# Third layer's attention in a four-layer fusion network: per-sequence products replaced by token tiles with a block-causal table

## What was changed

The attention goes by duos of two 128-token tiles, in a pipeline over the duos: while one duo's queries and values are made, the scores of the duo before it, the transposes of the one before that and the results of a fourth are under way. A tile of 128 queries is multiplied with the 256 keys of its own and the preceding tile, since a sequence spans at most two tiles; the table `mask2` (128 x 17 x 256, loaded from memory) is 0 for the keys of the same sequence up to the query and -1e30 elsewhere. The results come out token-major, so the transposes back are gone. Probabilities aren't normalised: the reciprocal of the row sum is a factor in the addition to `h`. The norm's transposes of the first four duos and the first logits are planned inside the pipeline. A small causal tile at the program's start is gone.

```diff
-        causal = sb("causal", [SEQ, SEQ])
...
+        v2 = carve(TILES * D).rearrange("p (i n) -> p i n", n=D)
+        pr = carve(TILES * 2 * P).rearrange("p (i n) -> p i n", n=2 * P)
+        pT = carve(2 * 4 * P).rearrange("p (r i n) -> p r i n", r=2, i=2)
+        st = carve(3 * TILES).rearrange("p (a i) -> p a i", a=3)
+        cursor[0] = max(cursor[0], HT * TOKENS)
+        mask2 = carve(TILES * 2 * P).rearrange("p (i n) -> p i n", n=2 * P)
...
+        TO_H2 = 3 * DUOS
+        LN2 = {DUOS - 2: range(0, 2), DUOS: range(2, 4), DUOS + 2: range(4, DUOS)}
...
-        for c in range(CHUNKS):
-            for j in range(2):
-                A.plan(("qk", c, j), (sem("qk_kept"), 2 * c + j + 1))
...
-            plan_h("out2", L2A, c)
-            plan_ln_after(L2F, c, 1)
+        for i in range(DUOS + 3):
+            if i < DUOS:
+                A.plan(("qk", i), (sem("qk_kept"), i + 1))
+                A.plan(("v2", i), (sem("v2_kept"), i + 1))
+                step("qkv2", i)
+            if 1 <= i <= DUOS:
+                A.plan(("s2", i - 1), (sem("s2_scaled"), i))
+                step("s2", i - 1)
+            if 2 <= i <= DUOS + 1:
+                A.plan(("pT2", i - 2), (sem("pT2_kept"), i - 1))
+                step("pT2", i - 2)
+            if i >= 3:
+                A.plan(("o2", i - 3), (h_ready, H(L2F, i - 3)))
+                step("o2", i - 3)
+            if i in LN2:
+                plan_ln(L2F, LN2[i], 1)
...
             wait_all(sp, L1F)
+            load(mask2, "mask2", "mask2_loaded")
             for dst, name in ((wq3, "wq3"), (wk3, "wk3"), (wv3, "wv3"), (wo3, "wo3")):
                 load(dst, name, "attn3_loaded")
...
+            def qkv2(d):
+                if d == 0:
+                    pe.wait_ge(sem("joined_kept"), 2)
+                pe.wait_ge(sem("normed"), DUOS * L2A + d + 1)
+                n = DUO_END[d] - 2 * P * d
+                dst = A.wait_free(pe, ("qk", d))
+                for j in range(HALVES):
+                    mm = product(dst[:, j * n:(j + 1) * n], lambda k: wq2[:, k, j * P:(j + 1) * P], lambda k: xn[:, k, duo(d)],
+                                 HALVES)
+                mm.then_inc(sem("qk_done"), 1)
+                dst = A.wait_free(pe, ("v2", d))
+                for i in DUO_TILES[d]:
+                    mm = product(dst[:, (i % 2) * D:(i % 2 + 1) * D], lambda k: xn[:, k, i * P:(i + 1) * P],
+                                 lambda k: wv2[:, k, :], HALVES)
+                mm.then_inc(sem("v2_done"), 1)
+
+            def s2(d):
+                pe.wait_ge(sem("qk_kept"), d + 1)
+                dst = A.wait_free(pe, ("s2", d))
+                for i in DUO_TILES[d]:
+                    k0 = max(i - 1, 0) * P
+                    mm = product(dst[:, (i % 2) * 2 * P:(i % 2 + 1) * 2 * P], lambda k: qk[:, k, i * P:(i + 1) * P],
+                                 lambda k: xn[:, k, k0:k0 + 2 * P], HALVES)
                 mm.then_inc(sem("s2_done"), 1)
...
+            def pT2(d):
+                pe.wait_ge(sem("s2_exp"), d + 1)
+                dst = A.wait_free(pe, ("pT2", d))
+                for i in DUO_TILES[d]:
+                    for k in range(2):
+                        at = (i % 2) * 2 * P + k * P
+                        tr = pe.transpose(dst[:, at:at + P], pr[:, i, k * P:(k + 1) * P], ident[:])
                 tr.then_inc(sem("pT2_done"), 1)
...
+            def o2(d):
+                pe.wait_ge(sem("pT2_kept"), d + 1)
+                pe.wait_ge(sem("v2_kept"), d + 1)
+                dst = A.wait_free(pe, ("o2", d))
+                for i in DUO_TILES[d]:
+                    keys = [i - 1, i] if i else [0]
+                    for k, at in enumerate(keys):
+                        mm = pe.matmul(dst[:, (i % 2) * D:(i % 2 + 1) * D], pT[:, d % 2, i % 2, k * P:(k + 1) * P],
+                                       v2[:, at, :], start=(k == 0), stop=(at == i))
+                mm.then_inc(sem("to_h"), 1)
...
             ln(L2A)
...
+            for i in range(DUOS + 3):
+                if i < DUOS:
+                    n = DUO_END[i] - 2 * P * i
+                    act.wait_ge(sem("qk_done"), i + 1)
+                    copy(qk[:, :, duo(i)], A.at(("qk", i))[:, 0:2 * n].rearrange("p (m n) -> p m n", m=HALVES), "qk_kept")
+                    act.wait_ge(sem("v2_done"), i + 1)
+                    copy(flat(v2, i), A.at(("v2", i))[:, 0:2 * n], "v2_kept")
+                if 1 <= i <= DUOS:
+                    act.wait_ge(sem("s2_shift"), i)
+                    for k in DUO_TILES[i - 1]:
+                        ins = act.activation(pr[:, k], pr[:, k], ACT.Exp, bias=st[:, 1, k:k + 1])
+                    ins.then_inc(sem("s2_exp"), 1)
+                if 2 <= i <= DUOS + 1:
+                    d = i - 2
+                    n = 2 * (DUO_END[d] - 2 * P * d)
+                    act.wait_ge(sem("pT2_done"), d + 1)
+                    if d >= 2:
+                        act.wait_ge(sem("to_h"), TO_H2 + d - 1)
+                    copy(pT[:, d % 2].rearrange("p i n -> p (i n)")[:, 0:n], A.at(("pT2", d))[:, 0:n], "pT2_kept")
+                if i in LN2:
+                    ln(L2F, LN2[i])
...
+            for i in range(DUOS + 3):
+                if 1 <= i <= DUOS:
+                    d = i - 1
+                    ts = slice(DUO_TILES[d][0], DUO_TILES[d][-1] + 1)
+                    n = 2 * P * len(DUO_TILES[d])
+                    dve.wait_ge(sem("s2_done"), d + 1)
+                    if d == 0:
+                        dve.wait_ge(sem("mask2_loaded"), 16)
+                    dve.scalar_tensor_tensor(pr[:, ts].rearrange("p i n -> p (i n)"), A.at(("s2", d))[:, 0:n], float(D) ** -0.5,
+                                             mask2[:, ts].rearrange("p i n -> p (i n)"), ALU.mult, ALU.add).then_inc(
+                        sem("s2_scaled"), 1)
+                    dve.wait_ge(sem("s2_scaled"), d + 1)
+                    link(dve.tensor_reduce(st[:, 0, ts], pr[:, ts], AX_X, ALU.max))
+                    dve.tensor_scalar(st[:, 1, ts], st[:, 0, ts], -1.0, None, ALU.mult).then_inc(sem("s2_shift"), 1)
+                if 2 <= i <= DUOS + 1:
+                    d = i - 2
+                    ts = slice(DUO_TILES[d][0], DUO_TILES[d][-1] + 1)
+                    dve.wait_ge(sem("s2_exp"), d + 1)
+                    link(dve.tensor_reduce(st[:, 0, ts], pr[:, ts], AX_X, ALU.add))
+                    link(dve.reciprocal(st[:, 2, ts], st[:, 0, ts]))
+                if i >= 3:
+                    d = i - 3
+                    to_h[0] += 1
+                    dve.wait_ge(sem("to_h"), to_h[0])
+                    for k in DUO_TILES[d]:
+                        ins = dve.scalar_tensor_tensor(h[:, k], A.at(("o2", d))[:, (k % 2) * D:(k % 2 + 1) * D], st[:, 2, k:k + 1],
+                                                       h[:, k], ALU.mult, ALU.add)
+                    ins.then_inc(h_ready, 1)
+                    stats(L2F, d)
             router(1)
             dense(1, L2F)
...
+def block_causal():
+
+    q = np.arange(TOKENS).reshape(TILES, P, 1)
+    k = np.maximum(np.arange(TILES) - 1, 0).reshape(TILES, 1, 1) * P + np.arange(2 * P)
+    return np.where((q // SEQ == k // SEQ) & (k <= q), 0.0, NEG).astype(np.float32).transpose(1, 0, 2)
```

More of the change, by code:

```diff
@@ L490, in build @@
                 plan_ln_after(L2A, c - 1)
-        VP = [(CHUNK_BATCHES[c] + 1) // 2 for c in range(CHUNKS)]
-        V0 = [sum(VP[:c]) for c in range(CHUNKS + 1)]
-        for c in range(CHUNKS):
-            for j in range(2):
-                A.plan(("qk", c, j), (sem("qk_kept"), 2 * c + j + 1))
[L496 to L506, removed]
-            plan_h("out2", L2A, c)
-            plan_ln_after(L2F, c, 1)
+        for i in range(DUOS + 3):
[14 more added lines that the diff above has]
+                plan_ln(L2F, LN2[i], 1)
         QUADS = EXPERTS // 2
@@ L736, in hT @@
                 if d == 0:
-                    pe.wait_ge(sem("pool_setup"), 5)
+                    pe.wait_ge(sem("pool_setup"), 4)
                 dst = F.wait_free(pe, ("hT", d))
@@ L963, in join @@
                     mm.then_inc(sem("joined"), 1)
-            def qkv2(c):
-                if c == 0:
+            def qkv2(d):
+                if d == 0:
                     pe.wait_ge(sem("joined_kept"), 2)
[L968 to L987, removed]
-                mm.then_inc(sem("s2_done"), 1)
[L990 to L995, removed]
-                tr.then_inc(sem("pT2_done"), 1)
@@ L1094, in _ @@
                      "in1": in1, "par1": par1, "out1": out1, "comp": comp, "f1": f1, "f2": f2, "qkv2": qkv2, "join": join,
-                     "s2": s2, "pT2": pT2, "o2": o2, "out2": out2, "dense": dense, "kv3": kv3, "q3": q3_,
+                     "s2": s2, "pT2": pT2, "o2": o2, "dense": dense, "kv3": kv3, "q3": q3_,
                      "s3": s3, "pT3": pT3_, "pv3": pv3, "out3": out3}
@@ L1154, in _ @@
             act.wait_ge(sem("gate_loaded"), 11 * 16)
```

(30 more changed lines are left out.)

## What the kernel has to compute

```python
def _L2_attn_ref(x, Wq, Wk, Wv, Wo):
    q = jnp.einsum('bse,ek->bsk', x, Wq)
    k = jnp.einsum('bse,ek->bsk', x, Wk)
    v = jnp.einsum('bse,ev->bsv', x, Wv)
    scores = jnp.einsum('bqk,bsk->bqs', q, k)
    S = scores.shape[-1]
    causal_mask = jnp.triu(jnp.ones((S, S), dtype=bool), k=1)
    scores = jnp.where(causal_mask[None], -jnp.inf, scores)
    attn = jax.nn.softmax(scores * Wq.shape[1] ** (-0.5), axis=-1)
    out = jnp.einsum('bqs,bsv->bqv', attn, v)
    return jnp.einsum('bqv,vo->bqo', out, Wo)
...
    h = h + _L1_ffn_ref(_layernorm(h, axis=-1), ...)
    h = h + _L2_attn_ref(_layernorm(h, axis=-1), L2_attn_Wq, L2_attn_Wk, L2_attn_Wv, L2_attn_Wo)
    h = h + _L2_ffn_ref(_layernorm(h, axis=-1), L2_ffn_Wg, L2_ffn_bg, L2_ffn_We, L2_ffn_be)
```

## Baseline

| | |
|---|---|
| median of 3 runs | 1816.94 us (1815.86 to 1817.08) |
| profiled execution | 1818.97 us, of which the span in the profile is 1817.2 us |
| TensorE (PE) busy | 1677.0 us, 92% of the span |
| VectorE (DVE) busy | 799.3 us, 44% |
| ScalarE (ACT) busy | 497.8 us, 27% |
| GpSimd (POOL) busy | 418.8 us, 23% |
| chain that ended last | PE 77%, DVE 11%, POOL 3%, issue 3% |

### Its profile

How to read it: one execution, slowest core, us unless ns; L and a number is a source line. 1 busy time by engine, 2 the same in 40 slices (tenths; PEclk the granted TensorE clock), 3 DMA queues, 4 the chain that set the end, 5 groups by cost and what they waited for, 6 DMA issues and landing times.

```text
span 1817.2 us, 22691 instructions
## 1 busy us (share of the span) xinstructions
PE 1677.0 (92%) x8028; PEld 1165.5 (64%) x8028; DVE 799.3 (44%) x1698; ACT 497.8 (27%) x962; POOL 418.8 (23%) x430
## 2 busy tenths in 40 slices
PE   5877698889899999999999999998999989998999
PEld 4532234438899999999985556776854456667444
DVE  3531688896211111111146740122456646774455
ACT  1243444451222122222226222223200045553000
POOL 0353777780211112111140000000100012321000
PEclk8989889996899999999999989998589999997999
DMA  5233534434446554413130000010000010000000
GB/s 169 64 100 91 126 105 87 98 83 145 153 163 214 201 198 182 154 38 140 42 107 1 1 29 1 1 47 0 1 1 1 1 47 1 1 1 1 12 17 21
DMA packets 59046, 129.17 MB, mean 71 GB/s; under 512 B 10563, under 2 KB 39268, under 8 KB 52388
## 3 DMA queue, kind: packets, MB, share of 16 engines
q1 hardware_dynamic: 54996, 116.96, 20.3%
q0 software_dynamic: 3936, 10.75, 1.8%
HBM read 196.35 MB, written 9.97 MB: 114 GB/s over the span
## 4 chain that ended last, share of the span: by engine, by line
PE 77%; DVE 11%; POOL 3%; issue 3%; ACT 2%; SPq 2%; DMA 2%; DVEq 0%; ACTq 0%; POOLq 0%
PE psum L722 41%; PE psum L1025 13%; PE psum L754 7%; PE psum L817 4%; DVE work L1724 2%; PE psum L732 2%; PE psum L1004 2%; PE psum L933 2%; DVE work L1858 1%; DVE work L1857 1%; SPq L622 1%; POOL work L1949 1%; POOL xn L1927 1%; ACT work L1125 1%; PE psum L1034 1%
## 5 line engine op out<-in xcount | busy, mean ns | idle before, releaser
L722 PE MATMUL psum<-work 128*128 128x128 f32 (+3 forms) x3400 | 470.7, 300 | 15.4 <-DMA work<-in_xp 15.4
L722 PEld LDWEIGHTS psum<-work 128*128 128x128 f32 x3400 | 440.3, 193 | 32.8 <-DMA work<-in_xp 15.4
L1025 PE MATMUL psum<-w_late,xn 128*128 128x512 f32 x544 | 241.8, 603 | 0.0
L1791 DVE TENSOR_TENSOR work<-sq,psum 128x512 f32<-128x512 f32 x82 | 56.3, 687 | 386.4 <-PE psum L722 374.6
L1025 PEld LDWEIGHTS psum<-w_late,xn 128*128 128x128 f32 x544 | 103.4, 193 | 128.4 <-issue 119.0
L1724 DVE TENSOR_TENSOR_SCAN work<-psum,work 128x414 f32<-128x414 f32 (+1 forms) x160 | 159.6, 1059 | 37.5 <-POOL work L1949 33.2
L817 PE MATMUL psum<-work,xn 128*128 128x408 f32 (+1 forms) x320 | 153.1, 587 | 23.9 <-POOL work L1949 23.4
L1949 POOL TENSOR_TENSOR work<-work 128x408 f32<-128x408 f32 (+1 forms) x160 | 161.3, 1044 | 52.8 <-PE psum L817 27.3
L1908 POOL TENSOR_TENSOR rs<-rs,power 128x4 f32<-128x4 f32 (+3 forms) x40 | 44.6, 1115 | 542.3 <-DVE rs L1418 536.1
L1608 DVE SCALAR_TENSOR_TENSOR h<-psum,gate,h 128x256 f32<-128x256 f32 x272 | 119.3, 479 | 106.7 <-PE psum L1025 104.0
L1125 ACT ACTIVATE work<-psum 68x364 f32<-68x364 f32 (+10 forms) x256 | 108.1, 464 | 138.6 <-PE psum L722 57.4
(11 more groups left out here) (269 smaller groups left out, 2054.2 us busy)
## 6 DMA issues: line engine op xcount, KB each, us to landing
work<-in_W SPq DMA_DIRECT2D x123, 1024.0 KB
work<-c_rows SPq DMA_DIRECT2D x48, 204.0 KB, 3.2
w_attn<-in_B SPq DMA_DIRECT2D x64, 128.0 KB, 2.5
work<-c_rows SPq DMA_DIRECT2D x32, 238.0 KB, 3.5
w_attn<-in_A SPq DMA_DIRECT2D x64, 64.0 KB, 2.2
w_attn<-in_A SPq DMA_DIRECT2D x32, 128.0 KB, 2.5
work<-y_rows SPq DMA_DIRECT2D x8, 512.0 KB, 7.5
w_late<-in_we SPq DMA_DIRECT2D x2, 2048.0 KB, 8.8
```

The source lines that it names most:

```text
L722: mm = pe.matmul(dst, lhs(k), rhs(k), start=(k == 0), stop=(k == parts - 1))
L1025: mm = pe.matmul(dst.rearrange("p (e n) -> p e n", e=2), xn[:, k, i * P:(i + 1) * P], w_last[:, 2 * q:2 * q + 2, k, :], start=(k == 0), st ...
L1791: dve.tensor_tensor(hm[:, j % 2, 4 * q:4 * q + 4, :].rearrange("p k n -> p (k n)"), sa[:, i % 2], A.at(("e3", j, q)), ALU.mult).then_inc(s ...
```

## Timing with the edit

New time over old: 0.9758, so faster.

The changed kernel takes 1771.93 us (median of 4 runs, 1770.06 to 1774.82) against 1816.40 us on the same chip: a ratio of 0.9758, 95% interval 0.9741 to 0.9775, 44.5 us less. In a later round of runs it took 1776.51 us against 1816.45, a ratio of 0.9776 (0.9754 to 0.9799). The profiled execution has a span of 1773.0 us.

The account below looks back on a forecast made before the run. TensorE was taken to bound the attention stage: 1201.2 + 58.3 + 3.7 = 1263 us, then a tail to the experts' start at likeliest 1280, 43 us earlier, with the expert stage unchanged. Forecast 1774 us, range 1764 to 1788.

Parts of the forecast that it names:

- TensorE is the limit: Attention stage: TensorE bounds the time, with 296 matmuls running without a gap for 50.3 us before the change.
- its new work of 135 products and 34 transposes: Attention stage: 135 matmuls of 128x128x256 at 0.43 us cost 58.3 us, 34 transposes of probabilities add 3.7 us.
- there is no less work than before: Attention stage: new TensorE products and transposes are no less work than the 50.3 us before.
- the gain comes from one stream and not from less work: Attention stage: TensorE's work becomes one stream, and that is the gain; experts start 43 us earlier.
- the stream would run at full clock: Attention stage: products and transposes, 58.3 and 3.7 us, run in one stream without the clock falling to half.
- The strongest way to a slower time: Attention stream: clock stays at half, 62 us become 124, kernel takes about 1840 us; slower given 0.03.
- the last tiles wait some 2.5 us for VectorE and GpSimd: End of the attention stage: the last tiles wait some 2.5 us for VectorE and GpSimd.
- the clock falls for part of the tail: Tail after the stream: clock expected to fall for part of it, experts starting at 1276 to 1284 us.
- 10 us at full clock: Normalisation and logits: over 19 us at half clock before, about 10 us at full, partly moved into the stream.
- The experts' start: Experts' first matmul after attention: at 1276 to 1284 us, likeliest 1280, 43 us earlier than before.
- VectorE stays under TensorE: Attention stage, per two tiles: VectorE needs some 6 us against TensorE's 7.4 us.

## Afterwards

### Why the prediction was right

The prediction was 1774 us, 1764 to 1788; measured were 1771.93 us against 1816.40, so 44.5 us less where 43 were forecast.

The main cause of the gain: the attention stage shrank from 121.65 to 82.46 us, because TensorE now works through it in one stream of 64.97 us at full clock, where before it had 50.34 us of dense products, a gap of 3.35 us, 49.08 us of short products between waits and 18.87 us of norm and logits, the last two at a granted clock of 0.50. By an estimate that takes a TensorE record at 0.50 to last twice as long as at 1.00, 23.6 of the 39.2 us come from the clock (busy time at 0.50 fell from 61.74 us to 14.48, and half of the difference is its price), 7.4 from less idle time (9.6 to 2.15 us) and some 8 from less work. Each half of the change brings a part. With the old per-sequence products only put into a pipelined order the kernel took 25.6 us less than before; with the new tiles kept in the old order of phases it took 18.7 us less. The two add up to about what the whole change gives (44.5 us in one round of runs, 39.9 in another).

Point by point:

- That TensorE is the limit and that its new work of 135 products and 34 transposes costs 58.3 + 3.7 = 62.0 us was right. The stream measured 64.97 us, which holds also 16 of the norm's transposes and 16 records of logits (some 3.3 us at the measured 0.11 and 0.1 us). (The prediction calls the 296 records of the old queries, values and scores matmuls; they are 148 matmuls of two records. Its sum doesn't use the slip.)
- That there is no less work than before was wrong. The prediction set the whole of the new work, 62 us, against the old queries, values and scores alone, 50.3 us. The old stage also had results and transposes, about 20 us by an estimate from the rates they reach in the pipelined old products (28 results in 3.13 us, 4 transposes back in 0.44, 7 of the probabilities in 0.42): 70 us in all. And with the new tiles in the old order the queries, values and scores themselves took 43.21 us, 7.1 less, at the same clock: the values need 68 records of 256 columns in place of 128, the scores 68 of 256 columns in place of 128 of 68.
- So that the gain comes from one stream and not from less work was only half of it: the new tiles, which the prediction counted as added work, bring 18.7 us without the new order. Behind the pipelined order they also shorten the tail: 14.5 us at half clock against 28.3 with the old chunks of six sequences. Of that difference 9.1 us are the last chunk's results and transposes back, the rest is norm and logits that the changed kernel has planned earlier.
- That the stream would run at full clock was right: 1.00 over all of it. The strongest way to a slower time, half clock through the stream, didn't come.
- That the last tiles wait some 2.5 us for VectorE and GpSimd was right: TensorE was idle for 2.15 us (in the second execution for another 1.29 later).
- That the clock falls for part of the tail was too mild for the first profiled execution, where it was at about 0.50 for all that followed the wait, and right for the second, where it was at 1.00 for another 2.6 us. The part left of norm and logits took 14.48 us; with the 3.3 us inside the stream that is 17.8 where the prediction had 10 us at full clock and some 4.5 for the fall. The stage by the prediction was 78.8 us (1201.2 to 1280) and measured 82.46 and, in the other execution, 81.50. The experts' start came out at 1279.9 us all the same, because the stage began 3.8 us earlier in the profiled execution, for which the prediction had no term. That part of the agreement is luck.
- That VectorE stays under TensorE was right within the stream: it idled 2.68 us in a lap of 7.35 us, one pair of tiles. At the end of the stage it isn't: there the chain of waits runs through VectorE from 1252.5 to 1265.4 us, though TensorE had other work until 1263.3.
- The prediction had no term for dividing out the row sums later. With the probabilities normalised before their transposes the stage grows by 5.2 us, in two pairs of traces: in both, the transposes of the last pair of tiles but one wait 4.0 us for VectorE, which has the addition, statistics and norm of earlier pairs to do first. The Trainium skill, "TensorE: Matmul & The Clock Gate", section "Architectural detail: the array is 16× 32×32, not 1× 128×128", says that VectorE's queue is strictly first in, first out; the trace agrees: in the first of these traces that pair's exponentials ended at 1256.23 us and their sum began at 1259.00, right behind the norm.

What brings the clock down in the kernel before, the 3.35 us gap or the short products with waits behind it, is open. Moving each chunk's softmax forward left a gap of 2.5 us; the clock fell again, and the kernel took 1811.93 us against 1815.83, 3.9 us less.

### What to carry to other kernels

Before counting matmuls, look at the granted clock by stretch: the same 68-row products took 0.224 us a record between waits at 0.50 and 0.112 in a dense stream at 1.00. When you do count, count the whole stage at one clock: the tiles multiply more keys and yet took 7.1 us less for queries, values and scores. Make the unit that drains last small, since what follows a whole tensor (here norm and router) starts from it and finds TensorE without filler. And take off the path between exponential and next product what can be applied later: here it waited there behind what else VectorE had in its order, and the stage grew by 5.2 us.

### What the runs showed of the hardware

The clock had two levels in those stretches of this stage that lie clear of a change: 1.00 and 0.50, which are 2.4 and 1.2 GHz. The Trainium skill, "TensorE: Matmul & The Clock Gate", section "What's actually happening", names the same two; the 68-row products at 0.112 and 0.224 us agree.

A pause isn't always followed by half clock, and its length alone doesn't tell. Ahead of this stage TensorE paused 1.15 us and went on at 1.00 (kernel before; the idle time before the record and what ended it in brackets):

```profile
1199.53 1.70 PE L732 MATMUL psum<-ident,sq 128*128 128x128 f32 x10 [1.15 <-DVE sq L1439]
```

Behind the scores it paused 3.35 us and went on at 0.50; with the softmax moved it paused 2.5 us, went on near full clock (0.96) for 0.9 us and then at 0.50. In the changed kernel the same pause of 2.15 us was followed by 0.51 at once in one execution and by 2.6 us at 1.00 in the other. In the kernel before the clock stayed at 0.50 for 68 us, until the experts' products, although TensorE was busy without a break for the last 18.87 of them. With the new tiles in the old order it fell too, but was back at 1.00 from 1265 to 1277 us, although TensorE still waited about 0.7 us in each pair.

One record of VectorE's norm (128 x 256) took 3.53 us in both executions of the changed kernel, where the others took about 0.40. It ran beside GpSimd's memset of 128 x 3808 (3.27 us); no run tests what links the two. In the second execution TensorE's wait of 1.29 us ended right behind it.
